# A wait behind every four row transfers of GpSimd in layer 0 of a four-layer transformer kernel

## The diff under test

Behind each fourth row transfer of a quarter GpSimd now waits until all transfers counted so far on that quarter's semaphore have landed. That makes 16 waits on GpSimd, one for each four of the 64 transfers. The transfers, their order and their data stay as they were; no other engine's list is touched. `TPC` is 4, `TILES // QUARTERS` is 8, and `at.start` is the quarter's first tile.

```diff
                 for t in range(at.start, at.stop):
                     pool.indirect_dma_start(rows_in, bass.IndirectOffsetOnAxis(ap=slot[:, n, t:t + 1], axis=0),
                                             z[:, t, :], None).then_inc(rows_sent[quarter], 16)
+                    if t % TPC == TPC - 1:
+                        pool.wait_ge(rows_sent[quarter], (n * TILES // QUARTERS + t - at.start + 1) * 16)
```

## The program it belongs to

```python
xn = _layernorm(x)
x = x + _L0_attn_ref(xn, ...) + _L0_ffn_ref(xn, ...)
# attn: a state-space recurrence over time, then a projection
#   h = dA * h + dB * u ;  y = C h + D u ;  residual + y @ W_out.T + b_out
# ffn: a shared expert and, for each token, the two best of eight experts
out = _swiglu(xf, sWg, sWu, sWd)
for e in range(8):
    out = out + w[:, e:e+1] * _swiglu(xf, Wg[e], Wu[e], Wd[e])
```

## Where the time went without the edit

| | us |
|---|---|
| median of 3 runs | 1381.5 |
| lowest and highest run | 1380.76, 1385.48 |
| the profiled execution | 1383.44 |
| its span in the profile | 1381.7 |

### Profiler output for the unedited kernel

One profiled execution on the slowest core, in us unless ns is written; L12 is line 12 of the kernel. 1 busy time (PEld: TensorE's weight loads), 2 busy tenths in 40 slices (PEclk: granted clock), 3 DMA queues, 4 the chain that ended last, 5 costly groups with the idle time before them and its releaser, 6 DMA issues. The chain is left out here.

```text
span 1381.7 us, 28274 instructions
## 1 busy us (share of the span) xinstructions
PE 1129.3 (82%) x9260; PEld 669.3 (48%) x9261; DVE 799.5 (58%) x1528; ACT 616.9 (45%) x1098; POOL 380.5 (28%) x504
## 2 busy tenths in 40 slices
PE   5551848878786799997996999999998499999696
PEld 2221527767643355554563555555545255555342
DVE  8520313333265688883457666666666488887344
ACT  5400213333242466665215555555555156666354
POOL 2377002554503244443503000000000044444102
PEclk9665898999997799999996999999999599999898
DMA  9541573344054233224300000000008132332002
GB/s 302 164 157 56 173 220 84 94 129 124 28 189 155 85 93 89 85 86 114 83 0 1 1 1 0 0 0 0 0 0 274 46 88 86 91 92 62 1 0 61
DMA packets 164846, 114.37 MB, mean 83 GB/s; under 512 B 16532, under 2 KB 157598, under 8 KB 164786
## 3 DMA queue, kind: packets, MB, share of 16 engines
q1 hardware_dynamic: 160178, 104.67, 25.3%
q0 software_dynamic: 4608, 8.93, 1.9%
HBM read 72.85 MB, written 37.55 MB: 80 GB/s over the span
## 5 line engine op out<-in xcount | busy, mean ns | idle before, releaser
L1645 DVE TENSOR_REDUCE at_mx<-banks 128x12 f32<-128x1536 f32 x128 | 225.1, 1759 | 82.9 <-PE banks L1513 80.2
L1629 ACT ACTIVATE at_p<-banks 128x512 f32<-128x512 f32 x384 | 213.9, 592 | 79.8 <-PE banks L1522 79.2
L1477 POOL TENSOR_SCALAR_AFFINE_SELECT at_p<-at_p 128x512 f32<-128x512 f32 x256 | 162.5, 636 | 255.3 <-ACT at_p L1629 252.7
L1522 PE MATMUL banks<-at_qbl,at_kst 128*128 128x512 f16 x384 | 129.8, 390 | 16.7 <-ACT at_p L1629 15.1
L492 POOL DMA_INDIRECT expert_outs<-ex_x_lo,rows_back_to x80 | 81.1, 1014 | 161.2 <-ACT ex_x_lo L606 142.2
L1067 DVE TENSOR_TENSOR ex_h_sb<-ex_sg,banks 128x512 f32<-128x512 f32 x56 | 38.4, 688 | 111.8 <-ACT ex_sg L558 42.6
L1468 POOL COPY at_va<-v_all 128x256 f32 (+1 forms) x32 | 12.7, 398 | 316.2 <-PEq L1496 316.2
L1879 PE MATMUL banks<-f_h_hi,w_hi_h 128*128 128x512 f16 x256 | 97.0, 379 | 0.0
L1880 PE MATMUL banks<-f_h_lo,w_hi_h 128*128 128x512 f16 x256 | 97.0, 379 | 0.0
L1881 PE MATMUL banks<-f_h_hi,w_lo_h 128*128 128x512 f16 x256 | 97.0, 379 | 0.0
L1532 PE MATMUL banks<-at_p,at_va 128*32 128x256 f32 x1024 | 85.4, 394 | 7.1 <-POOL at_p L1477 2.2
(11 more groups left out here) (394 smaller groups left out, 2362.5 us busy)
## 6 DMA issues: line engine op xcount, KB each, us to landing
xnT<-kernel_padded SPq DMA_DIRECT2D x8, 1024.0 KB
at_qst<-at_q_stacked SPq DMA_DIRECT2D x32, 256.0 KB, 3.0
at_ksc<-at_k_stacked SPq DMA_DIRECT2D x32, 256.0 KB, 3.3
at_kst<-at_k_stacked SPq DMA_DIRECT2D x32, 256.0 KB, 2.8
at_qbl<-at_q_stacked SPq DMA_DIRECT2D x128, 64.0 KB, 1.9
expert_rows<-ex_h_sb SPq DMA_DIRECT2D x1, 5760.0 KB, 17.9
gate_up_then_rows<-expert_rows SPq DMA_DIRECT2D x20, 260.0 KB, 3.0
ssm_powers<-kernel_padded SPq DMA_DIRECT2D x4, 1024.0 KB
```

The costliest lines, as they stand in the source:

```text
L1477: pool.affine_select(out=blk, in_=blk, compare_op=ALU.is_ge, fill=0.0, base=0, pattern=[[0, 4], [1, P]], channel_multiplier=-1).then_inc(p ...
L1522: pe.matmul(o, kst[m][:, g, kt * P:kt * P + P], qbl[m][:, g, :, qt * P:qt * P + P], start=True, stop=True).then_inc(t_mm, 1)
L1629: act.activation(dst, k.ps[:, T_B[(g * 3 + n) % 2], :].rearrange("p (j q) -> p j q", j=4), ACT.Exp, scale=scale).then_inc(p_ready, 1)
L1645: dve.tensor_reduce(mx[:, :, g * 4:g * 4 + 4].rearrange("p n j -> p j n"), k.ps[:, 0:4, 0:3 * P].rearrange("p j (n t) -> p j n t", t=P), A ...
```

## Timing with the edit

The edit saved 3.2% of the run time.

The changed kernel takes 1338.1 us (median of 4 runs, 1337.36 to 1340.65) against 1382.9 us of the kernel before beside it: a ratio of 0.968 (95% interval 0.9655 to 0.9702), 45 us less. The forecast was 1339. The profiled execution took 1337.36 us, with a span of 1335.6 us, 46.1 us under that of before. The total came out as forecast. Its two main terms did not: the stage up to the first load of rows gained more than forecast, and a part of that was given back behind it.

What follows compares the result with a forecast made beforehand. GpSimd's unbroken row transfers were taken to hold up the other engines in layer 0. 72.0 us of work stretched to 101.2 us ends at 160.3, not 203.0: 42.7 us gained, 1340.7 profiled, 1339 median; range 1311 to 1376 us.

Steps and rivals of the forecast that it cites:

- The crawl: Layer 0, beside the row transfers: PE's down projection matmuls come singly, 2.10 us apart; steps 0 and 3 start 90.1 us apart.
- The ceiling: Layer 0's stage up to the first load of expert rows: at the later step length, at most 72.0 us to gain.
- What the waits cost on GpSimd: GpSimd's row transfers: a group of four takes 7.55 us (6.2 to 8.9) in place of 5.0, last landing at 175 us.
- What a group still costs: Layer 0's stage: each group of four still holds up the work for 2.18 us (1.17 to 3.19) of its 7.55.
- rival 1: Layer 0's stage: the breaks free the engines entirely; 61 to 72 us gained, 1310 to 1320 us; chance 0.12.
- Lateness of the results: First result transfers behind GpSimd's rows: 15 us late at most, costed at nothing because four result buffers hold 32 us.
- what lies behind the load follows it one for one: After SyncE's first load of expert rows: everything later shifts by the load's gain, forecast at 42.7 us.
- The two rules: Skill advice against the change: wait late on a DMA (about 2.2 us exposed sixteen times); PE and ACT never wait on anyone.
- Rivals 2 and 3: Breaks too short: slowdown returns with each group, 1358 to 1376 us (0.11); or waits prolong it, 1387 to 1400 us (0.13).
- Rival 4: Layer 0: the slowdown has another cause, such as the loops' first pass; no change, 1378 to 1385 us; chance 0.06.
- The signs: Changed profile: groups 6.2 to 8.9 us apart, steps 0 and 3 20 to 35 us apart, first load at 142 to 180.
- The result transfers start late because GpSimd is still sending rows: GpSimd's queue at the end of the row transfers: listed as one of three observations that would make the prediction wrong.

Runs made afterwards that it cites:

- e1: The kernel before with all 64 row transfers left out, so the experts work on blank rows; 1317.6 us.
- e2: The kernel before with two GpSimd memsets of 768 elements behind each four row transfers, a break that waits for no landing; 1331.3 us.
- e5: The changed kernel with the second half's 32 row transfers left out, so that half's experts work on blank rows; 1324.3 us.
- e3: The kernel before with GpSimd waiting behind each four row transfers for the four before these, so at most eight are under way; 1386.7 us.
- e7: The changed kernel with the landing wait behind each two row transfers in place of each four; 1369.8 us.
- e8: The kernel before with one GpSimd memset of 768 elements behind each four row transfers; 1348.4 us.
- e6: The changed kernel with the first two bursts of result transfers moved ahead of the last two groups of row transfers; 1339.5 us.

## Review

### Why the prediction was right, point by point

**What bounds the kernel: right, and shown.** The crawl ends when the transfers are left out (e1), and when only their stream is broken (e2). The prediction read this from the crawl's coming and going with the transfers.

**The ceiling: 72.0 forecast, 63.0 measured.** The step that failed is taking the later step length for the first steps, and the rest of the stage at full speed. Without any transfers steps 0 to 3 still take 23.7 us, not 18.1, and the stage's work 80.5 us, not 72.0.

**What the waits cost on GpSimd: 7.55 us a group forecast, 7.99 measured**, the last group landing at 175 forecast, some 179 measured (issued by 177.1; the results behind it leave at 179.53). The bounds from the unloaded and the loaded landing (6.2 to 8.9) held, and the breaks (1.5 us or more forecast) were 1.58 us and more.

**What a group still costs: 2.18 us forecast, 0.3 measured.** This was the main term and it was oversized, even the lower bound of 1.17. ScalarE's 3.19 us of "remote" was taken as a hold with an ordinary part, and that stands: the matmuls that it waits for had ended at 227.07 us, 2.6 us ahead of it.

```profile
225.12 1.95 PE L726 MATMUL banks<-w_Wd,ex_h_sb 128*128 x16
```

The step that failed is pricing one engine's hold as a delay of all the stage's work. In the changed kernel "remote" still ends 21.1 us of ScalarE's waits and 22.6 us of VectorE's, where e1 has no such row. But ScalarE's waits from 59 to 144 us sum to 63.6 us in the one and 59.2 in the other: there are other waits to absorb a hold, for stores above all (23.9 us in the changed kernel, 29.5 in e1). So the load came at 143.63 and not at 160.3, and rival 1 was nearer to this stage than the forecast.

**Lateness of the results: nothing forecast, 8 to 11 us measured.** The forecast saw the lateness (15 us at most; it was 15.1: 179.53 against 143.63 + 20.8), and took four result buffers at 8 us each as 32 us of cover. The cover is 7.8 us by e5's rows. The step that failed is counting buffers from the first transfer on: VectorE's step for quad 4 runs well ahead of that quad's result, and the four-deep list of ids that it refills (`ids`) is freed by the landing of quad 0. The prediction named the price without the cover, up to 15 us. With the cover falls its step that what lies behind the load follows it one for one. What the row transfers beside the experts hold up there stands in no term of it either.

**The sum** was right because the two errors have opposite signs: 16.7 us more gained in the stage (59.4 against 42.7), 13.3 us lost behind it (59.4 less the 46.1 of the span). That they nearly cancel, so that the total is hit to 1 us, is luck.

**The two rules.** The advice to wait late (the Trainium skill, DMA: Bandwidth & Descriptors, Rules for kernel authors) spoke against the change, and the change is 45 us faster. But the landing wait isn't what helps: e3's waits make no break and gain nothing, e2 waits for no landing and gains as much. A wait has its price all the same, as the longer queue, most plainly in e7. The statement that PE and ACT never wait on anyone for the on-chip memory (the Trainium skill, SBUF — State Buffer, SBUF: two separate sides) can't be set against these runs, as they don't show by what resource the engines are held; that PE is held, e1 and e2 show.

**The rivals.** Rivals 2 and 3 turned on the break's length. With 1.03 us the stage still gains 37.6 us (e8: 203.03 less 165.48), so no break that the landing makes is too short. Rival 4 falls with e1. The clock stayed up, as forecast: 0.94 was granted from 92 to 144 us, near the level of 2.4 GHz.

**The signs.** Groups, breaks, the end of the rows, the down projections (23.2 us apart, 20 to 35 forecast), the two waits (each fell by more than half) and the first load (142 to 180) lay as forecast. The layers behind did not shift by the same: the first load moved by 59.4 us, the end by 46.1. The Toeplitz loads did not become the bound: no wait from 59 to 144 us is put down to one. "The result transfers start late because GpSimd is still sending rows" was listed as a sign of being wrong. It came true and cost 8 to 11 of the 15 us that it could, but did not turn the result.

### What to carry to other kernels

Where several engines slow down together and nothing on record ends their waits, lay their rows beside the list of the engine that issues transfers; here it was worth 45 us to break up GpSimd's stream of indirect transfers, and a few instructions of GpSimd's own did as well as a wait on the landing. A wait added to an issuing engine lengthens its queue, so the time at which the next user of that queue wants to start has to be found first. Count the cover of a ring of buffers from the step that refills it, not from the one that drains it.

### What the runs showed of the hardware

Indirect transfers that GpSimd issues without a break, one per 1.26 us, hold up TensorE, VectorE and ScalarE, and cost the stage 3.9 us for each four. PE then advances by ticks of about 0.7 us or twice that (187.13, 187.85, 189.27, 190.69 in e6). A break of 1.03 us in each 5.8 takes away 60% of that (25.4 against 63.0 us), one of 1.82 us 85%. In e6's unbroken eight from 180.73 us PE ran freely to 186.8 us, 6 us into the stream, and went by ticks behind that.

The bytes don't seem to matter. In e1 the rows are blank, so the result transfers have nothing to write, and the software queue moves 0.05 MB, where it moves 8.93 in the kernel before, row transfers included. Yet PE stands at "issue" at the end of a burst of four there as well, as in the earlier trace rows. The queue's rows of e1 (packets, MB, share of 16 engines) and PE's timeline:

```profile
q0 software_dynamic: 2560, 0.05, 0.1%
```

```profile
166.96 0.95 PE L768 MATMUL banks<-w_W_out,conv_chunk 128*128 128x128 f32 x7 [1.02 <-issue]
```

Which resource the issuing takes from the other engines stays open.
